# Graph network kernel: set-up reordered, second layer's coefficients moved, dense steps dealt anew

## The diff under test

ScalarE starts its weight loads only when the edges have landed. GpSimd instead of VectorE zeroes the node places in `XD`. Set-up forms the coefficients of layer 0 alone and stores them earlier; those of layer 1 are formed by VectorE during groups 0 to 3 of layer 0, from copies of the one-hot types (as bytes), the norms and the weights. The step that makes the relation matrices moves from group 2 to group 5. The dense steps are dealt anew:

| stage | dense steps before | after |
|---|---|---|
| layer 0 | 42 | 53 |
| relations | 1 | 0 |
| between layers 0 and 1 | 8 | 13 |
| layer 1 | 37 | 14 |
| between layers 1 and 2 | 2 | 2 |
| layer 2 | 14 | 22 |
| scores | 33 | 33 |

```diff
 def schedule():
-                    if l == 0 and s == 2:
+                    if l == 0 and s == 5:
                         items.append(("relations", l, s, take(DENSE["relations"])))
-        DENSE = {0: lambda s: 2 if s < HALF - 1 else 1, "relations": 1, "between": (0, 8, 2), 1: lambda s: 1 + int(s % 3 == 0), 2: lambda s: int(s % 2 != 0)}
+        DENSE = {0: lambda s: 3 if s < 12 else 1, "relations": 0, "between": (0, 13, 2), 1: lambda s: int(s % 2 == 0), 2: lambda s: int(s % 6 != 0)}
...
 SyncE
             sp.dma_start(ty_d.rearrange("o (t e) -> (o t) e", e=P), TU).then_inc(coefs_stored, 16)
+            sp.wait_ge(coefs_ready, 1)
+            sp.dma_start(cb_d[0].rearrange("b (t e) -> t b e", e=P), cut(WS, P)).then_inc(coefs_stored, 16)
+            sp.dma_start(ci_d.rearrange("o (t e) -> (o t) e", e=P), inv).then_inc(coefs_stored, 16)
             sp.wait_ge(parts_taken, 9)
...
-            for l, a in enumerate((WS, TM)):
-                sp.wait_ge(coefs_ready, l + 1)
-                sp.dma_start(cb_d[l].rearrange("b (t e) -> t b e", e=P), cut(a, P)).then_inc(coefs_stored, 16)
-            sp.dma_start(ci_d.rearrange("o (t e) -> (o t) e", e=P), inv).then_inc(coefs_stored, 16)
...
+                if kind == "relations":
+                    sp.wait_ge(coefs1_ready, 1)
+                    sp.dma_start(cb_d[1].rearrange("b (t e) -> t b e", e=P), cut(TM, P)).then_inc(coefs1_stored, 16)
...
 GpSimd
             g_.memset(big_i[:, :], BIG).then_inc(index_consts, 1)
+            g_.memset(XD[:, 0:LATE * D], 0.0)
+            g_.memset(XD[:, LATE_END * D:T * D], 0.0).then_inc(places_zeroed, 1)
...
 ScalarE
+            act.wait_ge(edges_loaded, 8 * 16)
             for dst_ap, src_ap in LOAD_LIST:
                 act.dma_start(dst_ap, src_ap).then_inc(weights_loaded, 16)
...
 VectorE
-            nc.vector.memset(XD[:, 0:LATE * D], 0.0)
-            nc.vector.memset(XD[:, LATE_END * D:T * D], 0.0).then_inc(places_zeroed, 1)
...
             for r in range(R):
                 nc.vector.tensor_scalar(OH[:, r * P:(r + 1) * P], ef[:, 2 * P:3 * P], float(r), None, ALU.is_equal)
+                nc.vector.tensor_scalar(OHU[:, r * P:(r + 1) * P], ef[:, 2 * P:3 * P], float(r), None, ALU.is_equal)
...
+            nc.vector.tensor_copy(nrm_late, nrm)
+            nc.vector.tensor_copy(wcb1[:, :], wcb[0:T, R * B:2 * R * B])
+
+            def edge_coefficients(a, types, weights, r):
+                for b in range(B):
+                    o, w = a[:, b * P:(b + 1) * P], weights[:, r * B + b:r * B + b + 1]
+                    if r == 0:
+                        last = nc.vector.tensor_scalar(o, types[:, 0:P], w, None, ALU.mult)
+                    else:
+                        last = nc.vector.scalar_tensor_tensor(out=o, in0=types[:, r * P:(r + 1) * P], scalar=w, in1=o,
+                                                              op0=ALU.mult, op1=ALU.add)
+                link(last)
+
             for r in range(R):
-                for l, a in enumerate((WS, TM)):
...
+                edge_coefficients(WS, OH, wcb[0:T, 0:R * B], r)
             nc.vector.tensor_tensor(cut(WS, P), cut(WS, P), bc_mid(nrm, B), ALU.mult).then_inc(coefs_ready, 1)
-            nc.vector.tensor_tensor(cut(TM, P), cut(TM, P), bc_mid(nrm, B), ALU.mult).then_inc(coefs_ready, 1)
...
                 if kind == "step":
+                    if l == 0 and 0 <= s < 4:
+                        edge_coefficients(TM, OHU, wcb1[:, :], 2 * s)
+                        edge_coefficients(TM, OHU, wcb1[:, :], 2 * s + 1)
+                        if s == 3:
+                            nc.vector.tensor_tensor(cut(TM, P), cut(TM, P), bc_mid(nrm_late, B), ALU.mult).then_inc(coefs1_ready, 1)
                     if s + 1 < NG[l]:
```

More of the change, by code:

```diff
@@ L135, in gnn_program @@
         b1c = sb("b1c", [P, 1])
+        wcb1 = sb("wcb1", [T, R * B])
         ATT = sb("ATT", [P, 1024])
@@ L167, in gnn_program @@
         BT = BT_cols[0:PART * NB, :]
-        SR_f, CT_f, CB_f = places(G[:, 4 * HALF * D:], P, [IP * D, PART * R, PART * NB])
+        SR_f, CT_f, CB_f, OHU_f, nrmL_f = places(G[:, 4 * HALF * D:], P, [IP * D, PART * R, PART * NB, R * P // 4, P])
+        OHU, nrm_late = OHU_f[0:T, :].bitcast(u8), nrmL_f[0:T, :]
         SR, CT, CB = SR_f[0:PART * R, :], CT_f[0:PART * NB, :], CB_f[0:PART * R, :]
@@ L193, in gnn_program @@
         places_zeroed, count_ends, counts_carried = (sem(n) for n in ("places_zeroed", "count_ends", "counts_carried"))
-        coefs_ready, coefs_stored = sem("coefs_ready"), sem("coefs_stored")
+        coefs_ready, coefs_stored, coefs1_ready, coefs1_stored = (sem(n) for n in ("coefs_ready", "coefs_stored", "coefs1_ready", "coefs1_stored"))
         weight_products, act_weights, dve_weights = (sem(n) for n in ("weight_products", "act_weights", "dve_weights"))
@@ L378, in _ @@
             sp.wait_ge(dense_weights, 7)
-            sp.wait_ge(coefs_stored, 64)
+            sp.wait_ge(coefs_stored, 48)
             def load_coefficients(l, g):
@@ L401, in next_coefficients @@
                             sp.wait_ge(products_made, n - 2)
+                        if g == NG[0]:
+                            sp.wait_ge(coefs1_stored, 16)
                         load_coefficients(*((l, g) if g < NG[l] else (l + 1, g - NG[l])))
@@ L884, in _ @@
             act.wait_ge(dense_weights, 7)
-            act.wait_ge(coefs_stored, 64)
+            act.wait_ge(coefs_stored, 48)
             def transposed(l, g):
@@ L947, in _ @@
                 if kind == "relations":
+                    act.wait_ge(coefs1_stored, 16)
                     act.wait_ge(weight_products, 4)
@@ L1065, in _ @@
             v.wait_ge(weights_loaded, LOADS * 16)
-            for r in range(R):
-                for l, a in enumerate((WS, TM)):
[L1068 to L1075, removed]
+            nc.vector.tensor_copy(nrm_late, nrm)
[9 more added lines that the diff above has]
+                link(last)
+            for r in range(R):
+                edge_coefficients(WS, OH, wcb[0:T, 0:R * B], r)
             nc.vector.tensor_tensor(cut(WS, P), cut(WS, P), bc_mid(nrm, B), ALU.mult).then_inc(coefs_ready, 1)
-            nc.vector.tensor_tensor(cut(TM, P), cut(TM, P), bc_mid(nrm, B), ALU.mult).then_inc(coefs_ready, 1)
             nc.vector.tensor_copy(wbc[:, 0:P], bemb[:, 0:1].broadcast_to([P, P]))
```

## The computation

```python
# network 0 (two layers, 4 bases, w_coe (2,8,4))
h = x @ W_emb + b_emb
norm = edge_norm(etype, dst)                    # 1 / count, per node
for l in range(2):
    W = einsum('rb,bdf->rdf', w_coe[l], bases[l])
    T = einsum('nd,rdf->rnf', h, W)
    agg = segment_sum(T[etype, src] * norm, dst, N)
    h = relu(bn(agg + h @ self_loop[l], l))
x = layernorm(x + h)
# network 1: relational layer (20 bases, mean by type), then 4-head attention over edges
h = sum_r mean_r(x[src]) @ W_r + x @ root + bias1
xl = h @ gat_w
alpha = softmax over edges of leaky_relu(a_src[src] + a_dst[dst])   # self loops added
x = layernorm(x + segment_sum(xl[src] * alpha, dst, N) + gat_bias)
```

## Baseline

| what | value |
|---|---|
| time, median of 3 runs | 1518.49 us (1510.98 to 1520.58) |
| profiled execution | 1518.63 us, its span 1516.9 us |
| TensorE (PE) busy | 1208.3 us, 80% |
| VectorE (DVE) busy | 977.6 us, 64% |
| GpSimd (POOL) busy | 862.7 us, 57% |
| ScalarE (ACT) busy | 726.8 us, 48% |

### Its profile

The page is one execution under the profiler, slowest core; times in us unless marked ns, Lnnn a source line. Parts: engine busy times, 40 slices in busy tenths (PEclk is TensorE's granted clock), DMA queues, the critical chain, the costliest instruction groups (busy, mean ns, idle before and its releaser), DMA issues. The chain is left out here.

```text
span 1516.9 us, 20385 instructions
## 1 busy us (share of the span) xinstructions
PE 1208.3 (80%) x5864; PEld 785.9 (52%) x5864; DVE 977.6 (64%) x2579; ACT 726.8 (48%) x2002; POOL 862.7 (57%) x803
## 2 busy tenths in 40 slices
PE   0449989539888999999999799999999878629860
PEld 0035555315554566666656556565655666518650
DVE  2964554305445479999999666656665579879860
ACT  0116655406444577777788623333332559713331
POOL 0777777777777777777500477700000377705775
PEclk9979999859999999999999899999999879859995
DMA  4345687516775546787875322212221224202321
GB/s 110 97 140 144 206 165 174 132 40 193 221 212 179 154 146 203 210 209 228 225 211 159 103 73 67 75 54 62 58 62 50 75 79 120 86 27 85 99 69 35
DMA packets 188204, 191.06 MB, mean 126 GB/s; under 512 B 27165, under 2 KB 149159, under 8 KB 187854
## 3 DMA queue, kind: packets, MB, share of 16 engines
q1 hardware_dynamic: 159398, 165.59, 38.1%
q0 software_dynamic: 25184, 21.18, 5.6%
q10 hardware_dynamic: 3512, 2.99, 0.9%
HBM read 141.98 MB, written 65.39 MB: 137 GB/s over the span
## 5 line engine op out<-in xcount | busy, mean ns | idle before, releaser
L504 POOL DMA_INDIRECT G<-l_d,slot_i x98 | 100.1, 1021 | 237.2 <-issue 237.2
L698 PE MATMUL BK<-CBM,V 128*128 128x512 f32 (+1 forms) x400 | 183.4, 602 | 0.0
L504 POOL DMA_INDIRECT G<-y_d,slot_i x98 | 105.7, 1079 | 134.1 <-issue 134.1
L1180 DVE TENSOR_TENSOR CBM<-CBM,EW 128x2048 f32<-128x2048 f32 (+1 forms) x50 | 112.4, 2249 | 101.5 <-ACT EW L890 88.5
L690 PE MATMUL BK<-CBM,V 128*128 128x512 f32 (+1 forms) x400 | 172.6, 584 | 0.0
L832 ACT ACTIVATE m<-BK 128x3 f32<-128x3 f32 x131 | 22.2, 169 | 309.6 <-PE BK L627 309.5
L622 PEld LDWEIGHTS BK<-KC,pT 128*128 128x128 f32 x782 | 107.0, 198 | 103.1 <-issue 101.6
L1139 DVE TENSOR_TENSOR var<-BK,m 128x3 f32<-128x3 f32 x131 | 20.7, 158 | 206.6 <-ACT m L832 206.4
L622 PE MATMUL BK<-KC,pT 128*128 128x129 f32 x782 | 117.7, 288 | 39.7 <-DVE Z L1157 38.5
L564 POOL DMA_INDIRECT out<-CBM,lead_i x98 | 98.9, 1010 | 82.8 <-ACT CBM L992 53.2
L1199 DVE SCALAR_TENSOR_TENSOR CBM<-TYP,EW 128x512 f32<-128x512 uint8 (+1 forms) x200 | 122.7, 676 | 21.4 <-PE BK L690 20.5
(11 more groups left out here) (300 smaller groups left out, 2671.4 us busy)
## 6 DMA issues: line engine op xcount, KB each, us to landing
CBM<-cb_d SPq DMA_DIRECT2D x48, 1024.0 KB
XB<-in_x SPq DMA_DIRECT2D x130, 192.0 KB
out<-Z SPq DMA_DIRECT2D x130, 192.0 KB
xs_d<-G SPq DMA_DIRECT2D x24, 256.0 KB, 7.6
hT_d<-EW SPq DMA_DIRECT2D x24, 256.0 KB, 2.8
h_d<-EW SPq DMA_DIRECT2D x24, 256.0 KB
EW<-hT_d SPq DMA_DIRECT2D x24, 256.0 KB, 3.5
EW<-xs_d SPq DMA_DIRECT2D x24, 256.0 KB, 7.4
```

What stands on the lines that cost most here:

```text
L504: g_.indirect_dma_start(out=to[:, t, :], out_offset=None, in_=table, in_offset=bass.IndirectOffsetOnAxis(ap=idx[:, t:t + 1], axis=0), boun ...
L698: last = nc.tensor.matmul(u, V[l][:, b * D:(b + 1) * D], cb[:, b, :], start=False, stop=(b == B - 1))
L1180: nc.vector.tensor_tensor(cb, cb, bc_mid(XT[n % 2][:, 0:c], B), ALU.mult).then_inc(coefs_applied, 1)
```

## Measured

New time over old: 1.0024, so close to no change.

The changed kernel takes 1520.92 us (median of 12 runs, 1517.99 to 1525.23) against 1518.26 us before (12 runs): a ratio of 1.0024, interval 1.0013 to 1.0036. The forecast was 1462 us.

What follows compares the result with a forecast made beforehand. GpSimd's serial indirect transfers and TensorE's work on them set the order until about 750 us; shifts summed to -60 us at layer 2's end, with 4 us kept for new waits: 1462 us, 8 in 10 between 1440 and 1492.

Steps and rivals of the forecast that it cites:

- 23 dense steps out of layer 1 return 81 us: Layer 1: it loses 23 dense steps, shrinking by 81 us, and GpSimd's 104.5 us of waiting for its end shrinks too.
- The price of 3.53 us a step: Dense steps in every stage: each costs 541.85 - 538.32 = 3.53 us, read where steps run alone.
- The forecast's own way to a slower kernel: Whole kernel: weights late (+10), look-ups and gathers pace layer 1 (-41), other costs paid: 1536 us; slower 0.05.
- I took layer 1 as TensorE's: Layer 1: TensorE, busy 95.64 us of 100, sets its length, so removing dense steps shrinks it.
- Layer 0 ends 25 us earlier: End of layer 0: the summed shift is -25 us, after -16 at the start of its second half.
- edges were taken to land near 11 us: Kernel start: edges, put before the weights, land near 11 us instead of 33.45 us.
- Filling the gap: Layer 0's first twelve groups: thirteen more dense steps, 46 us, fill TensorE's 35.8 us wait for gathered rows.
- where 9 were forecast: Layer 0's second half: summed shift goes from -16 us at its start to -25 us at its end.
- The edges in front bring the gathers forward: Set-up: edges ahead of the weights start gathers and the loop behind them about 22 us earlier.
- Eight more steps cost layer 2: Layer 2: eight more dense steps cost 28 us, paid in full since TensorE is busy 98.39 us of 100.
- forecast 18 for five steps: Between layers 0 and 1: the stretch gains five dense steps, costing 18 us.
- Forming the coefficients inside layer 0: Set-up and layers: forming one layer's coefficients less in set-up helps by some us, costs about as much inside layer one.

## Looking back

### Why the forecast of 1462 us was wrong

**The main cause.** The kernel did not get faster because the new deal of the dense steps, forecast to gain most, gains nothing. Put alone into the kernel before, it makes it 0.47% slower (1521.24 against 1514.44 us). The new set-up alone, with the dense steps dealt as before, makes it 0.78% faster (1503.06 against 1514.44 us). Together they came out at +0.24%. Stages are measured here from scan to scan: VectorE makes one scan per group of edge tiles, which marks the group. In the changed kernel layer 0 ends 2.1 us earlier, the stretch to layer 1 costs 19.4 us more, layer 1 returns 39.9 us where 81 were forecast, the stretch to layer 2 returns 3.3, and layer 2 costs 26.7 us more: together +0.8 us, with layer 1's return eaten up.

**The step that failed first: 23 dense steps out of layer 1 return 81 us.** From its first scan to its last, layer 1 went from 264.9 to 225.0 us, 39.9 us. The forecast's term was mis-sized in its price, and it left out the waits that took the place of the work.

The price of 3.53 us a step was read where steps run alone, one waiting for the other. In layer 1 they lie beside the groups' own work, and the distances between scans give other prices: before, a group took 13.2 us with two dense steps and 10.1 us with one; after, 10.1 us with one and 7.9 us with none. So the second step of a group is worth 3.1 us and the first only 2.2. The limit changes with it. The busy times of a group with two dense steps and of one with one, in the kernel before (length, PE, PEld, DVE, ACT, POOL, PEclk, DMA share, GB/s):

```profile
700.54:713.75 13.21, 13.21 (x71) 8.75 (x70) 11.95 (x41) 10.83 (x32) 10.46 (x10) 1.00 0.74 216
...
723.88:734.02 10.14, 8.92 (x42) 5.44 (x41) 9.61 (x32) 7.76 (x22) 8.01 (x7) 1.00 0.90 221
```

With two steps TensorE is full; with one VectorE is the fuller, and VectorE sets the 7.9 us of a group without any: with half of its multiply left out (2.29 to 1.23 us) they became 6.8 us. Before, three groups took 13.2 + 10.1 + 10.1 = 33.4 us; after, two take 18.0: over 24 groups 267 against 216 us, so 51 us were to be had from the 20 steps that left the stretch between the two scans, where 3.53 us each would be 71. (The other three lie outside these scans.)

TensorE's own time gives nearly the same sum. Its busy time in layer 1 before and after:

```profile
567.18:832.03 264.85, 253.88 (x1248) 163.07 (x1247) 243.96 (x795) 205.25 (x572) 142.50 (x124) 1.00 0.74 208
...
584.50:809.48 224.98, 201.49 (x871) 118.98 (x869) 199.25 (x635) 141.20 (x372) 132.23 (x109) 0.97 0.75 205
```

The 20 steps took 52.4 us of work from it, 2.6 us each. Of these, 12.5 us went into new waits and 39.9 came back. This is the account of TensorE's time in layer 1 (us; in the rows with halves the coefficients of two of the four bases are not multiplied, not loaded, or neither):

| kernel | layer 1 | busy | waits for transposed rows | for gathered rows | for VectorE |
|---|---|---|---|---|---|
| before | 264.9 | 253.9 | 0 | 0.5 | 9.9 |
| changed | 225.0 | 201.5 | 11.2 | 6.3 | 6.0 |
| changed, layer 1's coefficients stored earlier | 225.3 | 202.9 | 18.2 | 0 | 4.2 |
| changed, VectorE's multiply halved | 222.9 | 202.6 | 19.9 | 0 | 0.5 |
| changed, coefficient loads halved | 224.0 | 200.5 | 3.1 | 10.1 | 10.2 |
| changed, both halved | 214.4 | 199.3 | 14.7 | 0 | 0.5 |

Work and waits fill the layer in each row but the first, where 0.6 us are missing. Where one wait alone was taken away, another rose: these limits lie close together. Neither halving alone is worth more than 2.1 us, both together 10.6. The forecast's own way to a slower kernel had half of the 81 us come back because look-ups and gathers pace layer 1. That is the amount measured, but gathers are only one of these limits: with the coefficients stored earlier they came sooner, TensorE's wait for them was gone, and the layer took 225.3 us all the same. Why the transposed rows come late was not tested.

By halves, layer 1 returned the 17 us by which it started later up to group 12, whose scan stands at 701.2 us against 700.5 before, and the other 23 us behind it. The gathers bear on the first half: they start at 530.1 us against 531.8 before, because layer 0 ends hardly earlier, share GpSimd with the look-ups up to group 12, and TensorE's wait of 6.3 us for their rows falls there (at 665 to 671 us). That they alone set it is not shown: with the coefficients stored earlier the gathers started 8.0 us sooner, and the scan of group 12 came only 1.9 us sooner.

**TensorE's busy share misled.** I took layer 1 as TensorE's, from 95.64 us of 100. In the same row VectorE was busy 92.68 us, and once dense steps left, VectorE was the floor of the groups without one. The Trainium skill says in Perfetto Trace Analysis, Identifying the Most-Contended Engine, that the matmul busy share is no good measure of how close TensorE is to its roofline. No run here measures that distance.

**Layer 0 ends 25 us earlier: it ended 2.1 us earlier.** Three terms failed.
- The start: edges were taken to land near 11 us and landed at 17.0 us, so gathers began 15.4 and not 22 us earlier, and the first scan came 14.2 us earlier. SyncE alone needs until 9.7 us to issue the eight edge loads, the first at 1.44 us.
- The relation stage (the step that makes the relation matrices) was left out of the sum. From scan to scan the step that holds it took 40.9 us, 21.2 more than a plain step of 19.7; before it was 24.4 against 16.2, with one dense step in the difference. ScalarE waits 7.0 us there for the store of layer 1's coefficients, which SyncE issues only then, and TensorE waits 5.5 us for rows of `x` just ahead of it.
- Filling the gap worked: the 35.8 us that TensorE waited for gathered rows are gone. But from then on TensorE, not the gathers, ends layer 0: its second half returned 2.6 us where 9 were forecast, and the earlier gathers end in GpSimd's wait for layer 0's table (14.6 us instead of 3.8). That is why the two parts do not add: -0.78% and +0.47% would give -0.31%, and +0.24% was measured. With the store of the coefficients issued one group earlier, the one edit, the ratio fell from 1.0024 to 0.9980: about 6.7 us, most of this difference of some 8 us, came back.

**What held.** The edges in front bring the gathers forward, and alone that is worth 11.4 us at the end. Eight more steps cost layer 2 26.7 us (forecast 28), where TensorE is busy 97 us of 100. Between the layers 19.4 us were paid (forecast 18 for five steps), but that is partly luck: only four more steps lie between these two scans, 14 us at 3.53, and the other 5 us were not forecast. Forming the coefficients inside layer 0 costs little: its plain steps with three dense steps take 19.7 us, 16.2 plus the price of one, and as much with the new deal alone, where nothing is formed there.

On the edges, the Trainium skill has in DMA: Bandwidth & Descriptors, Why a DMA increments its semaphore by 16 and not by 1, that a transfer is spread over the largest number of engines up to 16 that divides the slowest dimension larger than 1 of its source and of its destination. The large edge loads have 97 rows, a prime, so by that rule each runs on one engine. The trace shows 15.6 us from the first issue (1.44 us) to the first use (17.02 us), with no weights in flight; no run here shows the engines.

### What to carry to other kernels

Price a movable piece of work in the stretch that it leaves and in the one that it joins, by the distance between repeating marks with and without it; its duration where it runs alone is neither. Count the pieces between the same two marks. Where moved work fills the wait of one engine, that wait no longer absorbs delays: look which small waits (here a store that SyncE issued only at its place in the schedule) then lie on the path. And two gains that both live on the same idle time must not be added.

### What the runs showed of the hardware

TensorE's granted clock was low behind waits of 5 to 7 us. Busy times around the relation stage of the changed kernel (columns as in the table of stretches above; PEclk is third from the end):

```profile
198.00:205.00 7.00, 0.87 (x8) 0.63 (x6) 0.00 (x0) 0.35 (x1) 5.37 (x6) 0.83 0.90 121
205.00:210.00 5.00, 3.77 (x16) 3.49 (x16) 0.00 (x0) 1.14 (x3) 3.89 (x4) 0.56 0.85 226
```

and of the kernel before:

```profile
136.00:140.00 4.00, 2.05 (x16) 1.86 (x16) 0.00 (x0) 1.86 (x5) 2.99 (x3) 1.00 0.43 124
```

TensorE had waited 5.5 us for rows of `x` until 191.2 us and was then nearly idle from 198 to 205 us. Over the next 5 us the granted clock is 0.56 in the mean, close to the lower of its levels (1.2 and 2.4 GHz), and the same 16 matmuls take 3.77 instead of 2.05 us. The 6.9 us wait so cost 1.7 us more than its length; with the store issued early they took 2.05 us again.

GpSimd's zeroing of 128x6144 took 5.21 us, against 5.18 us on VectorE: moving it costs nothing in the work itself.
